# Graph network kernel: target rows stored once in five pairs, constants and table waits moved into layer 0

## The diff under test

In the node stage the xl rows are still stored pair by pair; the xr rows go out once in five pairs, in one DMA. The load of the first group's source indices is issued ahead of the loop of the pairs instead of behind it. SyncE no longer waits for its stores at the end of the stage, nor ScalarE for the constants: the semaphores of the stores are kept over the barrier, and in layer 0 GpSimd waits for the xl table ahead of its first gather and SyncE for both tables ahead of its first window of xr. ScalarE issues the seven loads of constants at the start of layer 0; TensorE and DVE wait for them where they first use them.

```diff
-        xr_pairs = xr_table[0:nodes, :].rearrange("(q p b) d -> q p b d", b=2, p=P)
+        xr_rows = xr_table[0:nodes, :].rearrange("(q p b) d -> p q (b d)", b=2, p=P)
...
+        xr_of = xr[:, 0:blocks, :].rearrange("p (q b) d -> p q (b d)", b=2)
...
                     sp.dma_start(xl_pair[q.times(1)], ring_w[s]).then_inc(S(f"xl_out{s}"), 16)
-                    sp.wait_ge(S("xr_ready"), q.times(1, 1))
-                    sp.dma_start(xr_pairs[q.times(1)], xr_pair[:, q.times(1)]).then_inc(S("xr_out"), 16)
-
-                node_loop(sp, pairs, [(load, 0), (store, 7)])
+                    if s == R - 1:
+                        sp.wait_ge(S("xr_ready"), q.times(1, 1))
+                        sp.dma_start(xr_rows[:, bass.ds(q.times(1, 1 - R), R), :], xr_of[:, bass.ds(q.times(1, 1 - R), R), :])\
+                          .then_inc(S("xr_out"), 16)
+
                 for g in range(AHEAD):
                     sp.dma_start(src_idx[g][:, :], bass.AP(a["src"].tensor, g * G, [[T, P], [1, T]]))\
                       .then_inc(S(f"src_in0{g}"), 16)
-                sp.wait_ge(S("xr_out"), 16 * pairs)
-                for s in range(R):
-                    sp.wait_ge(S(f"xl_out{s}"), 16 * (pairs // R))
+                node_loop(sp, pairs, [(load, 0), (store, 7)])
...
                 node_loop(act, pairs, [(copy_xT, 0), (copy_out, 1)])
-                for t, n in ((bias, "bias"), (gamma, "gamma"), (beta, "beta"), (b2, "b2")):
-                    act.dma_start(t[:, :], a[n].partition_broadcast(P)).then_inc(S("late_in"), 16)
-                for t, n in ((w1, "W1"), (w2, "W2")):
-                    act.dma_start(t[:, :], a[n]).then_inc(S("late_in"), 16)
-                act.dma_start(b1[:, :], a["b1"].rearrange("(p o) -> p o", o=1)).then_inc(S("late_in"), 16)
                 act.wait_ge(S("act_ready"), 1)
                 act.wait_ge(S("pad_out"), 16 + 16 * -(-(nodes - real) // P))
-                act.wait_ge(S("late_in"), 112)
...
-        end_phase(*[f"src_in0{g}" for g in range(AHEAD)])
+        end_phase("xr_out", *[f"xl_out{s}" for s in range(R)], *[f"src_in0{g}" for g in range(AHEAD)])
+
+        def tables_stored(eng, tables):
+            if "xr" in tables:
+                eng.wait_ge(S("xr_out"), 16 * (pairs // R))
+            if "xl" in tables:
+                for s in range(R):
+                    eng.wait_ge(S(f"xl_out{s}"), 16 * (pairs // R))
...
                     span = near(g)
+                    if not g.at_least(1):
+                        tables_stored(sp, ("xr", "xl"))
                     sp.dma_start(xr_win[s][:, :], window(span[0])).then_inc(S(f"xr_in{s}"), 16)
...
             @block.gpsimd
             def _(pool):
+                tables_stored(pool, ("xl",))
                 with pool.Fori(0, groups // U) as j:
...
                 def merge_combine(m, k):
+                    pe.wait_ge(S("late_in"), 112)
                     pe.wait_ge(S("m_agg"), m.times(1, 1))
...
                 act.sem_inc(S("x1_out"), 16)
                 act.load([home], homes[0:1, 0:1])
+                for t, of in ((bias, "bias"), (gamma, "gamma"), (beta, "beta"), (b2, "b2")):
+                    act.dma_start(t[:, :], a[of].partition_broadcast(P)).then_inc(S("late_in"), 16)
+                for t, of in ((w1, "W1"), (w2, "W2")):
+                    act.dma_start(t[:, :], a[of]).then_inc(S("late_in"), 16)
+                act.dma_start(b1[:, :], a["b1"].rearrange("(p o) -> p o", o=1)).then_inc(S("late_in"), 16)
...
                 def merge_gamma(m, k):
+                    v.wait_ge(S("late_in"), 112)
                     v.wait_ge(S("m_a_normed"), m.times(1, 1))
```

## The program it belongs to

```python
def _L0_gnn_ref(x, edge_index, W_l, W_r, att, bias, ln_gamma, ln_beta):
    ...   # N = 12500; one self loop per node is added; src, dst = ei
    xl = (x @ W_l).reshape(N, HEADS, C)          # 4 heads x 32
    xr = (x @ W_r).reshape(N, HEADS, C)
    h = xl[src] + xr[dst]
    e = jnp.einsum('ehc,hc->eh', jax.nn.leaky_relu(h, NEG_SLOPE), att)
    emax = jax.ops.segment_max(e, dst, num_segments=N)
    ...
    p = jnp.exp(e - emax[dst])
    denom = jax.ops.segment_sum(p, dst, num_segments=N)
    alpha = p / denom[dst]
    msg = alpha[:, :, None] * xl[src]
    out = jax.ops.segment_sum(msg, dst, num_segments=N).reshape(N, HID) + bias
    out = out + x
    ...   # LayerNorm with gamma and beta

def _L1_gnn_ref(node_feat, edge_feat, src, dst, W1, b1, W2, b2):
    m = node_feat[src] + edge_feat
    neigh = jax.ops.segment_sum(m, dst, num_segments=node_feat.shape[0])
    h = 2.0 * node_feat + neigh
    h = h @ W1 + b1
    h = jnp.where(h > 0, h, 0.01 * h)
    return h @ W2 + b2

x = _layernorm(x + _L0_gnn_ref(x, edge_index, ...))
x = _layernorm(x + _L1_gnn_ref(x, edge_attr_128, src, dst, ...))
```

## The kernel as it stood

| | |
|---|---|
| measured, 3 runs | 4096.13 us median (4096.04 to 4099.73) |
| the profiled execution | 4095.71 us, span 4093.7 us |
| busy, share of the span | PE 74%, POOL 73%, PEld 62%, DVE 51%, ACT 39% |
| gathers of layer 0 (L757) | POOL, x1568, 1482.0 us busy, mean 945 ns, 488.9 us idle before |
| gathers of layer 1 (L1475) | POOL, x1568, 1480.5 us busy, mean 944 ns, 528.9 us idle before |
| the chain that ended last | POOL L1475 35%, issue 12%, all others 0% |
| DMA | mean 128 GB/s over the span |

### Its profile

How to read it: one execution, slowest core, us unless ns; L and a number is a source line. 1 busy time by engine, 2 the same in 40 slices (tenths; PEclk the granted TensorE clock), 3 DMA queues, 4 the chain that set the end, 5 groups by cost and what they waited for, 6 DMA issues and landing times. The chain is left out here.

```text
span 4093.7 us, 80435 instructions
## 1 busy us (share of the span) xinstructions
PE 3047.2 (74%) x19266; PEld 2546.2 (62%) x19267; DVE 2103.7 (51%) x8190; ACT 1600.6 (39%) x3439; POOL 2973.5 (73%) x3194
## 2 busy tenths in 40 slices
PE   6788888888888888888846666666666666666665
PEld 4566666666666666666636666666566656665665
DVE  6577777777777777777743222222322222222222
ACT  4465565555655655565612112121211212111221
POOL 1777777777777777777737777777777777777776
PEclk9899999999999999999978888888888888888888
DMA  6755555555555554555444444444444444444443
GB/s 203 196 141 132 136 138 134 134 133 139 133 136 133 136 136 134 134 132 141 131 84 130 116 118 123 117 118 117 123 117 118 117 122 118 118 117 117 123 117 84
DMA packets 459581, 525.86 MB, mean 128 GB/s; under 512 B 199115, under 2 KB 359287, under 8 KB 459551
## 3 DMA queue, kind: packets, MB, share of 16 engines
q0 software_dynamic: 100352, 208.93, 21.8%
q1 hardware_dynamic: 266498, 268.35, 21.5%
q10 hardware_dynamic: 92701, 48.23, 4.1%
HBM read 471.23 MB, written 53.95 MB: 128 GB/s over the span
## 5 line engine op out<-in xcount | busy, mean ns | idle before, releaser
L1475 POOL DMA_INDIRECT rows<-x_table,src_idx x1568 | 1480.5, 944 | 528.9 <-issue 528.6
L757 POOL DMA_INDIRECT rows<-xl_table,src_idx x1568 | 1482.0, 945 | 488.9 <-issue 465.1
L831 PE MATMUL pA<-wmsg,edge_of 128*128 128x136 f32 x3136 | 408.2, 283 | 133.1 <-DVE edge_of L1166 132.8
L1489 PE MATMUL pA<-edge_of,dst_row 128*128 128x128 f32 x1568 | 314.0, 382 | 238.0 <-DMA rows<-x_table,src_idx 230.5
L831 PEld LDWEIGHTS pA<-wmsg,edge_of 128*128 128x128 f32 x3136 | 381.8, 190 | 144.1 <-issue 141.4
L951 ACT ACTIVATE relu_h<-ph 128x512 f32<-128x512 f32 x392 | 231.1, 597 | 595.8 <-PE ph L789 595.8
L1561 ACT ACTIVATE relu_h<-ph,b 128x128 f32<-128x128 f32 x196 | 71.9, 367 | 977.6 <-PE ph L1525 937.8
L1489 PEld LDWEIGHTS pA<-edge_of,dst_row 128*128 128x128 f32 x1568 | 292.8, 288 | 253.5 <-issue 253.1
L789 PE MATMUL ph<-node_of,xr_win 128*128 128x512 f32 x784 | 402.9, 638 | 11.4 <-issue 10.3
L1005 ACT ACTIVATE node_of<-dst_row,first_node 128x1024 f32<-128x1024 int32 x196 | 406.6, 2075 | 4.2 <-DVE first_node L1083 4.2
L1489 PE MATMUL pT<-node_of,dst_row 128*128 128x128 f32 x1568 | 290.8, 362 | 157.4 <-DMA rows<-x_table,src_idx 147.4
(11 more groups left out here) (185 smaller groups left out, 5433.3 us busy)
## 6 DMA issues: line engine op xcount, KB each, us to landing
dst_row<-in_dst SPq DMA_DIRECT2D x196, 513.0 KB
dst_row<-in_edge_attr SPq DMA_DIRECT2D x195, 512.0 KB
rows<-xl_table,src_idx POOLq DMA_INDIRECT x1568
rows<-x_table,src_idx POOLq DMA_INDIRECT x1568
sums_table<-win ACTq DMA_DIRECT2D x196, 68.0 KB
xr_win<-xr_table SPq DMA_DIRECT2D x196, 64.0 KB
relu_h<-x_table SPq DMA_DIRECT2D x196, 64.0 KB
out_x<-relu_h ACTq DMA_DIRECT2D x196, 64.0 KB
```

The lines of the kernel that those rows point to most:

```text
L757: pool.indirect_dma_start(rows[s][:, t, 0:DW], None, xl_table[:, :], bass.IndirectOffsetOnAxis(ap=src_idx[s][:, t:t + 1], axis=0))\
L831: ins = pe.matmul(pA[k][:, 0:WC], edge_of[k][:, t, :], w[:, t, :], start=(t == 0), stop=(t == T - 1))
L1475: pool.indirect_dma_start(rows[s][:, t, 0:D], None, x1_table[:, :], bass.IndirectOffsetOnAxis(ap=src_idx[s][:, t:t + 1], axis=0))\
L1489: ins = pe.matmul(bank, m[:, t, :], one_hot[:, t, :], start=(k == 0 and t == 0), stop=(k == 1 and t == T - 1))
```

## Measured

Run time stayed within half a per cent, down by 0.28%.

The kernel takes 4085.31 us after the change (median of 10 runs, 4083.83 to 4086.65) against 4096.58 us before (10 runs, 4094.91 to 4099.73), measured beside it. The ratio is 0.9972, 95% interval 0.9964 to 0.9981, so 11.3 us or 0.28% less (0.19 to 0.36% by the interval). The profiled execution after took 4085.3 us.

What follows compares the result with a forecast made beforehand. It took GpSimd's issue of gathers to fill nearly the whole span, so the time follows the first gather. Node stage 9 us plus barrier 3.5 less 0.8 gave about 12 us less: 4084 us, 8 times in 10 between 4076 and 4091.

Steps and rivals of the forecast that it cites:

- The main mechanism: Node stage: SyncE's three issues a pair hold the engines; four of five xr stores fewer bring 1.60 to about 1.2 us.
- The node stage's term: Node stage: 1.60 us a pair falls to an estimated 1.38, over some 42 steady pairs, about 9 us saved.
- the issue ahead of the first load: Start of the node stage: one more issue ahead of the first load, 0.5 us counted against the gain.
- The barrier's term: End of node stage: SyncE's wait for stores and ScalarE's for constants fall after the barrier, data landed; 3.5 us saved.
- Four row buffers cover that: First groups of layer 0: ScalarE starts some 3.4 us later for seven more issues; four row buffers hide it.
- the gathers' row as unbroken: Both layers: 1568 gathers each, 945 and 944 ns; the time moves by as much as the first gather moves.
- The counter-case: Node stage: ten xr stores of 655 KB, 2.8 us each, all unhidden, add 28 us against 12 saved: 4112; slower 0.04.

## Looking back

### Why the prediction was right, though two of its terms were not

The forecast was 4084 us, with 4076 to 4091 as its range and 0.79 on faster by over 0.2%. Measured were 4085.3 us and 0.28% faster (0.19 to 0.36%). The main mechanism was right. That the sum came within 1.3 us was luck: the first gather moved by 17.1 us where 11.7 were forecast, and 6.8 us were lost behind it where nothing was.

**The main cause is SyncE's issue of DMAs in the node stage.** The prediction read that three issues a pair, of about 0.53 us each, set the pace there, and that storing xr rows once in five pairs would shorten it. That held. With the grouped stores alone the kernel took 4087.27 us against 4097.67, 10.4 us less (5.7 to 14.3 by the interval), of the whole change's 11.3. With one transfer of 512 bytes a pair put back on SyncE, and the stores still grouped, the stage ended at 101.5 us instead of 84.2 and the kernel took 4114.8 against 4105.4 before. Five pairs took 8.6 us with 15 issues before, 7.4 with 11 after and 9.7 with 16 in that kernel. So the gain lies in the issues saved, not in larger transfers. The Trainium skill ("DMA: Bandwidth & Descriptors", "Bandwidth") advises batches of 1 MiB and more for bandwidth. Here the stores were batched and bytes per second were not the limit: the DMA share was 0.73 before, and with the transfer of 512 bytes a pair added it was 0.69 in a slower stage.

**The node stage's term, 9 us, was 10.1.** The pace went from 1.68 to 1.43 us a pair, counted over 40 us, where 1.60 to 1.38 was assumed; the gain a pair was 0.25 us instead of 0.22. The pace before had been taken from one interval of 1.60 us that was shorter than the mean. The 10.1 already bear the issue ahead of the first load, for which 0.5 us were set against the sum (it came 0.46 us later, at 2.12), and with the stores grouped and nothing else moved the stage was 8.5 us shorter. So the term's size was right within what one trace can tell.

**The barrier's term, 3.5 us, was 7.0.** The prediction gave one sum for both moved waits, and 0.3 us against it for the new ones. The gap from DVE's last copy to the first gather fell from 11.3 to 4.3 us. It was the constants: the last of them took 6.4 us from issue to landing, until 101.1 us, while the last xl store had landed at 97.9. With SyncE's wait for its stores put back alone the gap was 5.7 us; with the stores grouped and all waits in their old place it was 12.4. The time to landing could have been read from the trace of before. The Trainium skill ("DMA: Bandwidth & Descriptors", "Anatomy of one DMA — SWDGE (gpsimd) path") puts the fixed cost of a transfer issued by GpSimd at about 2 us, most of it the confirmation of the last byte. These constants are issued by ScalarE, and they are above that: those of 64 KB took 3.0 to 6.3 us beside the stores.

**"Four row buffers cover that" was the step that failed.** The prediction let ScalarE start its groups 3.4 us later for free and took the gathers' row as unbroken. The first gather moved 17.1 us, and 6.8 of them were lost again. Of these 4.1 lie in layer 0, with one wait of 3.32 us at 141.7 us, where the gathers reuse a buffer. Two things changed on ScalarE. The seven constants stand ahead of its zeroing of the sums table, and the zeroing's own issue takes 9.9 us instead of 5.1; ScalarE begins its groups 12.6 us behind the first gather instead of 3.1. And it must wait for the zeroing's 6.9 MB to land before it loads the first sums, 12.5 us at that point. Where both waits were moved and the stores left pair by pair, the first gather came 6.7 us earlier and met a wait of 4.12 us, and the time fell by only 2.5 us, with an interval that includes no change at all. With the stores grouped alone, and the constants where they were, the first gather came at nearly the same time as there (98.3 and 98.9 us), and no gather waited.

The landing is what released the stalled gather. In the four traces in which the constants stand ahead of a zeroing in one transfer, the gather ran 5.8 us behind ScalarE's first load of sums, which waits for that landing, and the wait was what the load came later than 44.0 us behind the first gather: 3.32 us for 47.3 after, 5.39 us for 49.5 with the small transfer put back. With the constants issued by GpSimd in the node stage the zeroing's issue took 5.7 us, the load came 43.6 us behind the first gather, no gather waited over 0.9 us, and layer 0 took 1960.8 us from first to last gather, against 1962.6 after and 1958.6 before. There the gathers started 5.5 us later than after, but the stalls stand in kernels whose gathers start later still, at 98.9 and 108.0 us. Taking the landing wait away did not shorten layer 0 either: with the zeroing in two transfers it still took 1963.1 us, with waits of 2.00 and 1.35 us; there the two issues held ScalarE for 14.6 us. So the loss comes through ScalarE's queue, by the landing in the kernel after; how much ScalarE's late start alone would have cost there is not shown.

**Still open.** The other 2.7 us that went missing lie at the change of layers (0.9), in layer 1 (0.8) and behind the last gather (1.1). Each is one profile against one, and the runs after differ by 2.8 us among themselves, so no cause is claimed.

**The counter-case came only in small.** It had each 655 KB store hold up the loads behind it by 2.8 us, for 4112 us. The issues behind such a store did take longer, by about 1.0 us in five pairs in all, and this was not hidden: four issues fewer at 0.55 us are 2.2 us, and five pairs took only 1.2 us less (8.6 to 7.4).

### What to carry to other kernels

Count the DMA issues of a queue in one turn of a loop: where the instructions of one issuing engine follow each other without a wait, as here at about 0.53 us each, an issue saved shortens the turn, and a tiny transfer added costs about as much as the one saved. Before a wait is moved behind a barrier, read the time from issue to landing of everything that the barrier waits for, and look for the one that lands last. When a paced engine is started earlier, follow its first ring of buffers: what frees them must start earlier by as much, or the gain is handed back there. Here that was one large transfer on another engine's queue, and the seven small ones put ahead of it.

### What the runs showed of the hardware that was not expected

- A DMA of 64 KB issued by ScalarE right behind its 6.9 MB zeroing, which has one 544-byte run for each of 12,928 rows, held the engine for 28.57 us; the same issue ahead of it took 0.36 us. The Trainium skill ("DMA: Bandwidth & Descriptors", "Queues, rings and completion order") says that ScalarE's DMAs share one row of rings, used in order on each DMA engine; this wait agrees with that.
- The zeroing's own issue took 5.1 to 5.7 us with nothing but one transfer ahead of it (four traces) and 9.9 to 12.6 us with the seven constants ahead as well (four traces).
- Fifty transfers of 512 bytes on SyncE made the node stage 17.3 us longer than after, 0.35 us each (17.3 / 50), while the traffic from 40 to 60 us fell from 273 to 206 GB/s. The two traces are from different chips; on a third chip the stage with SyncE's store wait put back ended at 83.4 us, near the 84.2 after.
- In the node stage, whose loads and stores SyncE issues, the time from issue to landing grew with the load on the DMA engines: the loads of x took 2.1 us at a DMA share of 0.72 before and 2.8 us at 0.88 after (medians from 36 to 80 us).
